# One MoE kernel: the last adapter split over two banks with early residual products, and the last sequences routed in three groups instead of two

## The chip, the cores and the metric

The kernel runs on one core of a Trainium2 chip. The metric is the device time of one execution in microseconds (us), as a median of several executions. TensorE (PE) does matrix products and transposes, VectorE (DVE) elementwise work and reductions, ScalarE (ACT) activations and copies, GpSimd (POOL) some small arithmetic and the indirect transfers, SyncE (SP) most plain transfers. Engines run their own instruction streams in order and meet only at semaphores.

## The reference

Eight sequences of 256 tokens with 256 channels go through two layers.

```python
x = x + ffn0(adapter0(x))       # adapter: x + relu(x W1 + b1) W2 + b2, then layer norm
                                # ffn0: quantised 256->1024, depthwise conv, silu, 1024->256
x = x + moe(adapter1(x))        # adapter1: x + relu(x Wd + bd) Wu + bu, then layer norm
# moe, per token: scores = sigmoid(xf @ router.T); s = scores + router_bias
#   4 groups of 4 experts; keep the 2 groups with the best sum of their two best
#   top 4 experts of those; weights = scores / their sum * 2.5
#   out = sum over the 4 of weight * (silu(xf Wg) * (xf Wu)) Wd
```

## The kernel before

**Two phases.** In the first, the eight sequences (b = 0 to 7, NB = 8) run as a software pipeline through adapter 0, the quantised feed-forward, adapter 1, layer norm and router. A tile is 128 tokens, so a sequence is two tiles. In the second, 79 expert tiles (TILES) of 128 routed rows each run one after the other in `steps`: transpose (`x_by_width`), gate and up product (`gate_and_up`), transpose (`hidden_by_width`), down product (`expert_out`), with ACT and DVE between. The first 24 (EARLY) hold rows of sequences 0 to 4 only, the rest need all sequences.

**The order is written by hand** for each engine; whatever stands behind a waiting instruction on its engine waits too. For the end of the first phase it is, in the kernel before:

- PE: `ffn_out(7, 1)`, `adapter1_in(7)` (transposes of xs into bank p_a), `adapter1_hidden(7)` (down projection, same bank), `normed_by_width(6)`, `logits(6)`, `adapter1_out(7)` (residual product with the identity at L708, bias product at L709, up projection at L710, twice), then `start_experts`: 14 filler products (`keep_clock`), `places(2)`, 6 fillers, `x_by_width(0)`. Then `steps(0, 1)`, `normed_by_width(7)`, `steps(1, 3)`, `logits(7)`, `steps(3, 8)`, `places(3)`, and the remaining steps.
- DVE: `adapter1_norm(6)`, `keep_logits(6)`, `group_sums(2)`, `adapter1_stats(7)`, `group_ranks(2)`, `top_experts(2)`, `choices(2)`, `weights(2)`, `destinations(2)`, `adapter1_norm(7)`, `steps(0, 2)` and on. The routing of the last group is spread over steps 2 to 8.
- ACT: `adapter1_x(7)`, `adapter1_relu(7)`, `normed_by_width(6)`, `scores(2)` (a sigmoid), copies of rows, then the tiles; `scores(3)` stands after `x_copy(4)` and ahead of `gate(3)`.
- POOL: `send(1, k)` (four indirect transfers for each tile of group 1), `rstd(6)` after three of them, the fourth, `rstd(7)` (inverse deviation for the last layer norm), then `send(2, 0..3)` and `send(3, 0..1)`, then `give_back` for every expert tile.
- SP: loads expert tiles (`load_tile`, L407) as soon as all sends of groups 0 and 1 have landed; 14 buffers (XR).

**Routing groups.** ROUTE cuts the sequences into groups that are routed together: (0,3), (3,5), (5,7), (7,8). For each, `scores`, `group_sums`, `group_ranks`, `top_experts`, `choices` (which writes mask_b), `weights` (s_route), the counting products `places` on PE (s_pre), and `destinations` (s_dest), which releases the sends. `scores(h)` waits for `weights(h - 1)`, since both use one buffer. `adapter1_norm(7)` on DVE reads p_a, and the PE's `normed_by_width(7)` waits for its xf. `x_by_width(1)` waits for group 2's destinations, because `places(2)` writes the second of the two banks that expert tiles are transposed into.

Of the kernel before, what the change touches and what calls it, by code (L numbers as in the profile page):

```python
# [14 lines left out]
P = 128  # L15
# [10 lines left out]
def build(nc, x, xT, id0, id1, l0_w1, l0_b1, l0_w2b2, l0_gamma, l0_beta, w1T, conv, w2T,  # L26
# [21 lines left out]
    ROUTE = [(0, 3), (3, 5), (5, 7), (7, 8)]  # L48
# [17 lines left out]
    with ExitStack() as ctx:  # L66
# [274 lines left out]

        def p_ad1(b):
            return p_a if b == NB - 1 else p_c

        def places_bank(h):
            if h < EARLY_GROUPS - 1:
                return p_tok
            return p_pair[1] if h == EARLY_GROUPS else p_a
# [108 lines left out]
        def _(pool):  # L457
# [88 lines left out]
            send(1, 3)  # L546
            rstd(NB - 1, mv_c, rstd_c, s_mvc, s_rsc)
            for k in range(4):
                send(2, k)
            for k in range(2):  # L550
                send(3, k)
            last_slot = pool.to_reg(TOK * TOP_K - 1)
# [15 lines left out]
        def _(pe):  # L568
# [108 lines left out]
            def adapter1_in(b):  # L677
# [3 lines left out]
                elif b < NB - 1:  # L681
                    pe.wait_ge(s_lg, b)
                else:
                    pe.wait_ge(s_deq, NB)
                    pe.wait_ge(s_dest, EARLY_GROUPS)
                for k in range(DK):
                    for j in range(TB):
                        ins = pe.transpose(p_ad1(b)[:, k * S + j * P:k * S + (j + 1) * P],
# [3 lines left out]
            def adapter1_hidden(b):  # L692
                pe.wait_ge(s_x1Te, b + 1)
                pe.wait_ge(s_p1[b % 2], N_P1 * seq(b))
                for k in range(DK):
                    ins = pe.matmul(p_ad1(b)[:, 0:S], wdn[b % 2][:, k, :], x1T[:, k, :], start=k == 0, stop=k == DK - 1)
                ins.then_inc(s_zk, 1)

            def adapter1_out(b):

                pe.wait_ge(s_zr, b + 1)
                if b < PE_BIAS:
                    pe.wait_ge(s_x1b, b + 1)
                for j in range(TB):
                    if b < PE_BIAS:
                        pe.matmul(p_ad1(b)[:, j * D:(j + 1) * D], ident[:], x1b[:, j, :], start=True, stop=False)
                    else:
                        pe.matmul(p_ad1(b)[:, j * D:(j + 1) * D], ident[:], xs[:, TB * b + j, :], start=True, stop=False)  # L708
                        pe.matmul(p_ad1(b)[:, j * D:(j + 1) * D], ones[0:1, :], bup[b % 2][0:1, :], start=False, stop=False)  # L709
                    ins = pe.matmul(p_ad1(b)[:, j * D:(j + 1) * D], zk[:, j * P:(j + 1) * P], wup[b % 2][:],  # L710
                                    start=False, stop=True)
                ins.then_inc(s_yk, 1)

            def normed_by_width(b):
                pe.wait_ge(s_xf, b + 1)
                if b == NB - 1:
                    pe.wait_ge(s_lg, b)
                for k in range(DK):
# [14 lines left out]
            def places(h):  # L733
# [5 lines left out]
                if h < EARLY_GROUPS - 1:  # L739
                    pe.wait_ge(s_x1, TB * p_tok_use["sequence"] + 1)  # L740
                    p_tok_use["places"] = h + 1
                elif h == EARLY_GROUPS:
                    pe.wait_ge(s_silu, NP * NB)
                else:
                    pe.wait_ge(s_deq, NB)
                    if h >= EARLY_GROUPS:
                        pe.wait_ge(s_xf, NB)
# [71 lines left out]
            ffn_out(NB - 1, 1)  # L819
            adapter1_in(NB - 1)  # L820
            adapter1_hidden(NB - 1)
            normed_by_width(NB - 2)
            logits(NB - 2)
            adapter1_out(NB - 1)
# [6 lines left out]
            def x_by_width(n):  # L831
                wait_loaded(pe, n)
                if n == 1:
                    pe.wait_ge(s_dest, EARLY_GROUPS + 1)
# [37 lines left out]
            def start_experts():  # L872
# [3 lines left out]
                keep_clock(p_pair[0][:, :], 14)  # L876
                places(2)
                keep_clock(p_pair[0][:, :], 6)
                pe.wait_ge(s_dest, EARLY_GROUPS)
# [31 lines left out]
            steps(0, 1)  # L911
            normed_by_width(NB - 1)
# [3 lines left out]
            places(3)  # L916
# [16 lines left out]
        def _(act):  # L933
# [90 lines left out]
            def adapter1_x(b):  # L1024
                act.wait_ge(s_x1T, b + 1)
                copy(x1T[:].rearrange("p k t -> p (k t)"), p_ad1(b)[:, :]).then_inc(s_x1Te, 1)

            def adapter1_relu(b):
                act.wait_ge(s_zk, b + 1)
                act.activation(zk[:], p_ad1(b)[:, 0:S], ACT.Relu, bias=bdn[b % 2][:, 0:1]).then_inc(s_zr, 1)  # L1030
# [105 lines left out]
            hidden_integers(NB - 1, 1)  # L1136
            normed_rows(NB - 3, 0)
# [4 lines left out]
            scores(2)  # L1142
# [7 lines left out]
            scores(3)  # L1150
# [507 lines left out]
```

## Time and profile before

| what | value |
|---|---|
| time before, median of 3 runs | 369.75 us (369.39 to 371.92) |
| the profiled execution's own time | 370.94 us |
| its span in the trace | 369.1 us |
| PE busy | 330.7 us, 90% of the span |
| DVE busy | 271.6 us, 74% |
| ACT busy | 206.5 us, 56% |
| POOL busy | 176.7 us, 48% |

Times in the trace run from the start of the span. A timeline row has the start, the duration, the engine, the line, the operation, what it writes and reads, and how many instructions are merged in it; in brackets the idle time before it and who ended it. A row of stretches has the stretch, its length, the busy time and instruction count of the engines asked for, the granted clock of TensorE (1.00 is 2.4 GHz, 0.50 is 1.2 GHz), the busy share of the DMA engines and GB/s. With all engines the order is PE, PE weight load, DVE, ACT, POOL.

### The profile page before, as it was taken

To read this page: it belongs to the slowest core of one execution; us is meant where nothing else is said; L and a number is where in the kernel's file an instruction comes from. 1 tells how busy PE (TensorE), PEld (TensorE's weight loads), DVE (VectorE), ACT (ScalarE), POOL (GpSimd) and SP (SyncE) were. 2 spreads that over 40 slices of the span, in tenths; PEclk is the share of its full clock that TensorE was granted. 3 is DMA by queue.
4 is the path that set the end of the run, shared out by engine and by line. 5 is a ranking of instruction groups with operands and counts; after the bars stand their busy time and mean duration, and the time that the engine had idled before them with its cause. 6 is when DMAs were issued, how large, how long until landed. Compare 5 with 4: busy or idle time off the path is not lost.

```text
span 369.1 us, 7448 instructions
## 1 busy us (share of the span) xinstructions
PE 330.7 (90%) x1906; PEld 249.6 (68%) x1906; DVE 271.6 (74%) x887; ACT 206.5 (56%) x421; POOL 176.7 (48%) x220
## 2 busy tenths in 40 slices
PE   8977798999996939979887978999999999999994
PEld 3543676868685738866554466878888888888841
DVE  1489899999999999899952655783456556555596
ACT  1558778778789736994554057555544444443301
POOL 4510001212121038786774157777777777655630
PEclk9988999999999976999995698999999999999999
DMA  6635367757554006273272635898855554679696
GB/s 218 206 89 91 110 135 251 219 103 240 145 202 72 0 8 137 88 149 111 91 154 71 189 96 139 213 236 237 277 185 153 170 150 134 193 216 365 238 358 227
DMA packets 56119, 61.53 MB, mean 167 GB/s; under 512 B 10754, under 2 KB 51213, under 8 KB 56080
## 3 DMA queue, kind: packets, MB, share of 16 engines
q1 hardware_dynamic: 47440, 41.83, 43.4%
q0 software_dynamic: 6864, 16.86, 13.0%
q10 hardware_dynamic: 1776, 2.38, 1.9%
q8 instruction: 17, 0.28, 0.3%
q14 instruction: 22, 0.18, 0.2%
HBM read 39.85 MB, written 23.15 MB: 171 GB/s over the span
## 4 chain that ended last, share of the span: by engine, by line
PE 50%; DVE 32%; issue 7%; POOL 5%; ACT 4%; DVEq 0%; ACTq 0%; POOLq 0%
PE p_tok L847 18%; PE p_tok L869 9%; PE p_pair L838 5%; DVE cb L1255 4%; PE p_tok L571 3%; POOL sent L527 3%; DVE cb L1260 2%; DVE gb L1244 2%; DVE q L1269 2%; DVE ya L1208 2%; DVE ya L1204 2%; DVE yk L1204 2%; DVE bn_c L1196 1%; DVE bn_a L1196 1%; DVE q L1229 1%
## 5 line engine op out<-in xcount | busy, mean ns | idle before, releaser
L847 PE MATMUL p_tok<-gate_up,x1T 128*128 x316 | 82.2, 383 | 0.0
L527 POOL DMA_INDIRECT sent<-rows,dest x64 | 63.9, 998 | 29.0 <-issue 18.0
L1478 DVE SCALAR_TENSOR_TENSOR ya<-zk,act,p_tok 128x128 f32<-128x128 f32 x79 | 27.4, 347 | 52.9 <-ACT zk L1060 51.7
L847 PEld LDWEIGHTS p_tok<-gate_up,x1T 128*128 128x128 f32 x316 | 54.6, 193 | 4.2
L935 ACT ACTIVATE x1T<-p_pair 128x256 f32<-128x256 f32 x79 | 30.2, 383 | 39.4 <-PE p_pair L838 39.4
L869 PE MATMUL p_tok<-down,za 128*128 x158 | 48.4, 388 | 0.0
L1060 ACT ACTIVATE zk<-p_tok 128x128 f32<-128x128 f32 x79 | 22.0, 278 | 35.4 <-PE p_tok L847 35.4
L558 POOL DMA_INDIRECT done<-zb,home x31 | 30.9, 997 | 10.9 <-issue 5.5
L838 PE MATMUL p_pair<-ident,act 128*128 128x128 f32 x158 | 30.6, 276 | 1.5 <-DVE dest L1407 1.5
L869 PEld LDWEIGHTS p_tok<-down,za 128*128 128x128 f32 x158 | 24.1, 192 | 6.9 <-issue 1.0
L838 PEld LDWEIGHTS p_pair<-ident,act 128*128 128x128 f32 x158 | 22.3, 143 | 9.5 <-issue 1.9
L506 POOL TENSOR_SCALAR rstd_c<-mv_c 128x2 f32<-128x2 f32 x8 | 2.6, 326 | 52.0 <-DVE mv_c L1199 52.0
L954 ACT ACTIVATE cb<-gb,convs 128x256 f32<-128x256 f32 x48 | 26.1, 593 | 2.1 <-DVE gb L1244 1.6
L1255 DVE SCALAR_TENSOR_TENSOR cb<-gb,convs,cb 128x256 f32<-128x256 f32 x48 | 23.1, 522 | 0.3 <-ACT cb L954 0.3
L506 POOL TENSOR_SCALAR rstd_a<-mv_a 128x2 f32<-128x2 f32 x8 | 2.6, 330 | 41.8 <-DVE mv_a L1199 41.8
L1244 DVE TENSOR_TENSOR gb<-p_pair,deq_bc 128x512 f32<-128x512 f32 x32 | 22.0, 687 | 0.9 <-PE p_pair L632 0.7
L643 PE MATMUL p_pair<-gb,diag 128*128 128x256 f32 x96 | 22.4, 382 | 0.0
L1260 DVE SCALAR_TENSOR_TENSOR cb<-gb,convs,cb 128x256 f32<-128x256 f32 x48 | 22.4, 507 | 0.0
L632 PE MATMUL p_pair<-qT,ternary 128*128 128x256 bf16 x128 | 21.4, 299 | 1.0 <-ACT act L971 0.9
L974 ACT ACTIVATE act<-cb 128x512 f32<-128x512 f32 x24 | 15.0, 626 | 12.8 <-DVE cb L1260 12.8
L1269 DVE TENSOR_REDUCE q<-p_tok 128x1 f32<-128x1024 f32 x16 | 19.4, 1215 | 0.1
L643 PEld LDWEIGHTS p_pair<-gb,diag 128*128 128x128 f32 x96 | 17.6, 189 | 2.2
(275 smaller groups left out, 739.8 us busy)
## 6 DMA issues: line engine op xcount, KB each, us to landing
act<-sent SPq DMA_DIRECT2D x79, 129.0 KB, 2.5
gate_up<-in_gate_upT SPq DMA_DIRECT2D x4, 1024.0 KB, 6.8
rows<-done SPq DMA_DIRECT2D x8, 512.0 KB, 7.1
sent<-pad SPq DMA_DIRECT2D x17, 129.0 KB, 5.2
ga<-in_l_gamma SPq DMA_DIRECT2D x16, 128.0 KB, 3.2
be<-in_l_beta SPq DMA_DIRECT2D x16, 128.0 KB, 4.5
down<-in_downT SPq DMA_DIRECT2D x4, 512.0 KB, 7.7
xTb<-in_xT SPq DMA_DIRECT2D x7, 256.0 KB, 3.0
```

What stands on the lines that cost most here:

```text
L527: pool.indirect_dma_start(out=sent[:, :], in_=rows[:, t % RT, c, :], in_offset=None, out_offset=bass.IndirectOffsetOnAxis(ap=dest[:, t, c: ...
L558: pool.indirect_dma_start(out=done[:, :], in_=yr[n % YR], in_offset=None, out_offset=bass.IndirectOffsetOnAxis(ap=home[:, n % YR:n % YR + ...
L643: ins = pe.matmul(p_pair[m % 2][:, c * S:(c + 1) * S], diag[:, PE_PAIRS.index(p), c, k, :], gb[m % 2][:, c, k:k + S], start=k == 0, stop=k ...
L838: ins = pe.transpose(p_pair[n % 2][:, k * P:(k + 1) * P], xr[n % XR][:, k * P:(k + 1) * P], ident[:])
L847: ins = pe.matmul(p_tok[:, n % 2 * 512:n % 2 * 512 + 2 * HI], xTe[n % 2][:, k, :], gate_up[:, bass.ds(e, 1), k, :], start=k == 0, stop=k = ...
L869: pe.matmul(y_place(n), hTe[n % 2], down[:, bass.ds(e, 1), :], start=True, stop=True).then_inc(e_y, 1)
L935: return act.activation(o, i_, ACT.Copy)
L1244: dve.tensor_tensor(gb[m % 2][:, :, 1:S + 1], p_pair[m % 2][:, :].rearrange("p (c t) -> p c t", c=2), deq_bc[b % 2][:].rearrange("p (a t) ...
L1255: marks.append(mark(dve.scalar_tensor_tensor(cb[m % 2][:, c, :], gb[m % 2][:, c, 0:S], convs[:, ch, 0:1], cb[m % 2][:, c, :], ALU.mult, AL ...
L1260: ins = dve.scalar_tensor_tensor(cb[m % 2][:, c, :], gb[m % 2][:, c, 2:S + 2], convs[:, ch, 2:3], cb[m % 2][:, c, :], ALU.mult, ALU.add)
L1269: link(dve.tensor_reduce(q[:, 0, :], p_tok[:, j * F:(j + 1) * F], AX_X, ALU.max, apply_absolute_value=True))
L1478: dve.scalar_tensor_tensor(he[n % 2], sg[n % 2], xr[n % XR][:, D + 1:D + 2], p_tok[:, n % 2 * 512 + HI:n % 2 * 512 + 2 * HI], ALU.mult, AL ...
```

## The change

- ROUTE becomes (0,3), (3,5), (5,6), (6,7), (7,8): the old group 2 is split in two, and the last group becomes group 4.
- `adapter1_in(7)` and `adapter1_hidden(7)` use bank p_pair[1], so p_a can already take the residual and bias products of sequence 7 (`adapter1_base`), half 0 ahead of the hidden product and half 1 behind it. The up projections (`adapter1_up`) follow around `logits(6)`.
- On DVE, routing of sequence 5 (new group 2) is spread among the residuals, statistics and norm of sequence 6; only its weights and destinations stand behind `keep_logits(6)`. New group 3 (sequence 6) is routed whole between there and `adapter1_norm(7)`.
- `places(2)` moves ahead of the fillers (bank p_pair[0]), `places(3)` goes behind `steps(0, 1)` and ahead of `normed_by_width(7)` (bank p_c), which waits for its destinations. Fillers: 2 before `adapter1_in(7)`, 16 in `start_experts`, none between.
- On POOL, `send(2, 0)` goes ahead of `rstd(7)`.

```diff
@@ -45,7 +45,7 @@
     ROW = sent.shape[1]
     REGION = TOK + P
 
-    ROUTE = [(0, 3), (3, 5), (5, 7), (7, 8)]
+    ROUTE = [(0, 3), (3, 5), (5, 6), (6, 7), (7, 8)]
     GT = max(TB * (hi - lo) for lo, hi in ROUTE)
 
 
@@ -339,13 +339,18 @@
         def p_ad(b):
             return p_c if b == 1 else p_a
 
+        def p_ad1_in(b):
+            return p_pair[1] if b == NB - 1 else p_c
+
         def p_ad1(b):
             return p_a if b == NB - 1 else p_c
 
         def places_bank(h):
             if h < EARLY_GROUPS - 1:
                 return p_tok
-            return p_pair[1] if h == EARLY_GROUPS else p_a
+            if h == len(ROUTE) - 1 or h < EARLY_GROUPS:
+                return p_a
+            return p_pair[0] if h == EARLY_GROUPS else p_c
 
         block = ctx.enter_context(nc.Block())
 
@@ -544,11 +549,13 @@
                 send(1, k)
             rstd(NB - 2, mv_c, rstd_c, s_mvc, s_rsc)
             send(1, 3)
+            send(2, 0)
             rstd(NB - 1, mv_c, rstd_c, s_mvc, s_rsc)
-            for k in range(4):
-                send(2, k)
+            send(2, 1)
             for k in range(2):
                 send(3, k)
+            for k in range(2):
+                send(4, k)
             last_slot = pool.to_reg(TOK * TOP_K - 1)
 
             def give_back(n):
@@ -681,11 +688,10 @@
                 elif b < NB - 1:
                     pe.wait_ge(s_lg, b)
                 else:
-                    pe.wait_ge(s_deq, NB)
-                    pe.wait_ge(s_dest, EARLY_GROUPS)
+                    pe.wait_ge(s_silu, NP * NB)
                 for k in range(DK):
                     for j in range(TB):
-                        ins = pe.transpose(p_ad1(b)[:, k * S + j * P:k * S + (j + 1) * P],
+                        ins = pe.transpose(p_ad1_in(b)[:, k * S + j * P:k * S + (j + 1) * P],
                                            xs[:, TB * b + j, k * P:(k + 1) * P], ident[:])
                 ins.then_inc(s_x1T, 1)
 
@@ -693,28 +699,42 @@
                 pe.wait_ge(s_x1Te, b + 1)
                 pe.wait_ge(s_p1[b % 2], N_P1 * seq(b))
                 for k in range(DK):
-                    ins = pe.matmul(p_ad1(b)[:, 0:S], wdn[b % 2][:, k, :], x1T[:, k, :], start=k == 0, stop=k == DK - 1)
+                    ins = pe.matmul(p_ad1_in(b)[:, 0:S], wdn[b % 2][:, k, :], x1T[:, k, :], start=k == 0, stop=k == DK - 1)
                 ins.then_inc(s_zk, 1)
 
-            def adapter1_out(b):
-
-                pe.wait_ge(s_zr, b + 1)
+            def adapter1_base(b, j):
                 if b < PE_BIAS:
                     pe.wait_ge(s_x1b, b + 1)
+                    pe.matmul(p_ad1(b)[:, j * D:(j + 1) * D], ident[:], x1b[:, j, :], start=True, stop=False)
+                else:
+                    pe.wait_ge(s_p1[b % 2], N_P1 * seq(b))
+                    if b == NB - 1:
+                        pe.wait_ge(s_deq, NB)
+                        pe.wait_ge(s_dest, EARLY_GROUPS)
+                    pe.matmul(p_ad1(b)[:, j * D:(j + 1) * D], ident[:], xs[:, TB * b + j, :],
+                              start=j == 0 or b < NB - 1, stop=False, skip_group_check=b == NB - 1 and j == 1)
+                    pe.matmul(p_ad1(b)[:, j * D:(j + 1) * D], ones[0:1, :], bup[b % 2][0:1, :], start=False, stop=False,
+                              skip_group_check=b == NB - 1 and j == 1)
+
+            def adapter1_up(b, j):
+                pe.wait_ge(s_zr, b + 1)
+                ins = pe.matmul(p_ad1(b)[:, j * D:(j + 1) * D], zk[:, j * P:(j + 1) * P], wup[b % 2][:],
+                                start=False, stop=True, skip_group_check=b == NB - 1 and j == 1)
+                if j == TB - 1:
+                    ins.then_inc(s_yk, 1)
+
+            def adapter1_out(b):
+
+                pe.wait_ge(s_zr, b + 1)
                 for j in range(TB):
-                    if b < PE_BIAS:
-                        pe.matmul(p_ad1(b)[:, j * D:(j + 1) * D], ident[:], x1b[:, j, :], start=True, stop=False)
-                    else:
-                        pe.matmul(p_ad1(b)[:, j * D:(j + 1) * D], ident[:], xs[:, TB * b + j, :], start=True, stop=False)
-                        pe.matmul(p_ad1(b)[:, j * D:(j + 1) * D], ones[0:1, :], bup[b % 2][0:1, :], start=False, stop=False)
-                    ins = pe.matmul(p_ad1(b)[:, j * D:(j + 1) * D], zk[:, j * P:(j + 1) * P], wup[b % 2][:],
-                                    start=False, stop=True)
-                ins.then_inc(s_yk, 1)
+                    adapter1_base(b, j)
+                    adapter1_up(b, j)
 
             def normed_by_width(b):
                 pe.wait_ge(s_xf, b + 1)
                 if b == NB - 1:
                     pe.wait_ge(s_lg, b)
+                    pe.wait_ge(s_dest, len(ROUTE) - 1)
                 for k in range(DK):
                     for j in range(TB):
                         ins = pe.transpose(p_c[:, k * S + j * P:k * S + (j + 1) * P], xf[:, j, k * P:(k + 1) * P], ident[:])
@@ -739,12 +759,14 @@
                 if h < EARLY_GROUPS - 1:
                     pe.wait_ge(s_x1, TB * p_tok_use["sequence"] + 1)
                     p_tok_use["places"] = h + 1
+                elif h < EARLY_GROUPS:
+                    pe.wait_ge(s_deq, NB)
+                elif h == len(ROUTE) - 1:
+                    pe.wait_ge(s_xf, NB)
                 elif h == EARLY_GROUPS:
                     pe.wait_ge(s_silu, NP * NB)
                 else:
-                    pe.wait_ge(s_deq, NB)
-                    if h >= EARLY_GROUPS:
-                        pe.wait_ge(s_xf, NB)
+                    pe.wait_ge(s_lg, NB - 1)
                 pe.matmul(out_[:, 0:n * E], before[:], mask_b[:, lo:hi, :], start=True, stop=False,
                           skip_group_check=True)
                 for t in range(hi - 1):
@@ -817,11 +839,16 @@
             ffn_out(NB - 1, 0)
             adapter1_out(NB - 2)
             ffn_out(NB - 1, 1)
+            keep_clock(p_tok[:, 512:1024], 2)
             adapter1_in(NB - 1)
+            adapter1_base(NB - 1, 0)
             adapter1_hidden(NB - 1)
+            adapter1_base(NB - 1, 1)
             normed_by_width(NB - 2)
+            adapter1_up(NB - 1, 0)
             logits(NB - 2)
-            adapter1_out(NB - 1)
+            adapter1_up(NB - 1, 1)
+            places(2)
             tile_expert = {}
 
             def experts(first):
@@ -831,7 +858,7 @@
             def x_by_width(n):
                 wait_loaded(pe, n)
                 if n == 1:
-                    pe.wait_ge(s_dest, EARLY_GROUPS + 1)
+                    pe.wait_ge(s_zr, NB)
                 if n >= 2:
                     pe.wait_ge(e_xTc, n - 1)
                 for k in range(DK):
@@ -873,10 +900,8 @@
                 pe.wait_ge(s_ew, 2 * (NB - 4) * 16)
                 pe.wait_ge(s_table, 1)
                 experts(0)
-                keep_clock(p_pair[0][:, :], 14)
-                places(2)
-                keep_clock(p_pair[0][:, :], 6)
-                pe.wait_ge(s_dest, EARLY_GROUPS)
+                keep_clock(p_tok[:, 512:1024], 16)
+                pe.wait_ge(s_dest, EARLY_GROUPS + 1)
                 pe.wait_ge(s_x1, TB * NB)
                 x_by_width(0)
 
@@ -909,11 +934,12 @@
 
             start_experts()
             steps(0, 1)
+            places(3)
             normed_by_width(NB - 1)
             steps(1, 3)
             logits(NB - 1)
             steps(3, 8)
-            places(3)
+            places(4)
             steps(8, TILES + 2)
 
             pe.wait_ge(e_h, TILES)
@@ -1023,11 +1049,11 @@
 
             def adapter1_x(b):
                 act.wait_ge(s_x1T, b + 1)
-                copy(x1T[:].rearrange("p k t -> p (k t)"), p_ad1(b)[:, :]).then_inc(s_x1Te, 1)
+                copy(x1T[:].rearrange("p k t -> p (k t)"), p_ad1_in(b)[:, :]).then_inc(s_x1Te, 1)
 
             def adapter1_relu(b):
                 act.wait_ge(s_zk, b + 1)
-                act.activation(zk[:], p_ad1(b)[:, 0:S], ACT.Relu, bias=bdn[b % 2][:, 0:1]).then_inc(s_zr, 1)
+                act.activation(zk[:], p_ad1_in(b)[:, 0:S], ACT.Relu, bias=bdn[b % 2][:, 0:1]).then_inc(s_zr, 1)
 
             def normed_by_width(b):
                 act.wait_ge(s_xfT, b + 1)
@@ -1134,12 +1160,13 @@
             hidden_integers(NB - 1, 0)
             adapter1_relu(NB - 2)
             hidden_integers(NB - 1, 1)
+            scores(2)
             normed_rows(NB - 3, 0)
             normed_rows(NB - 3, 1)
             adapter1_x(NB - 1)
             adapter1_relu(NB - 1)
             normed_by_width(NB - 2)
-            scores(2)
+            scores(3)
             normed_rows(NB - 2, 0)
             normed_rows(NB - 2, 1)
             x_copy(0)
@@ -1147,7 +1174,7 @@
             normed_by_width(NB - 1)
             steps(1, 3)
             x_copy(4)
-            scores(3)
+            scores(4)
             gate(3)
             out_copy(1)
             steps(4, 5)
@@ -1554,32 +1581,38 @@
             list_rows(False)
             list_taken()
             hidden_residual(NB - 1, 0)
+            group_sums(2)
             adapter1_stats(NB - 2)
             hidden_residual(NB - 1, 1)
+            group_ranks(2)
             adapter1_norm(NB - 2)
-            keep_logits(NB - 2)
-            group_sums(2)
-            adapter1_stats(NB - 1)
-            group_ranks(2)
             top_experts(2)
             choices(2)
+            keep_logits(NB - 2)
             weights(2)
             destinations(2)
+            group_sums(3)
+            adapter1_stats(NB - 1)
+            group_ranks(3)
+            top_experts(3)
+            choices(3)
+            weights(3)
+            destinations(3)
             adapter1_norm(NB - 1)
             steps(0, 2)
             keep_logits(NB - 1)
             steps(2, 3)
-            group_sums(3)
+            group_sums(4)
             steps(3, 4)
-            group_ranks(3)
+            group_ranks(4)
             steps(4, 5)
-            top_experts(3)
+            top_experts(4)
             steps(5, 6)
-            choices(3)
+            choices(4)
             steps(6, 7)
-            weights(3)
+            weights(4)
             steps(7, 8)
-            destinations(3)
+            destinations(4)
             steps(8, 10)
             list_sizes(True)
             steps(10, 11)
```

## Rows read from the trace of the kernel before

**Rows 1.** Stretches, all engines: before the tiles, and tiles in full run

```profile
195.40:209.00 13.60, 12.91 (x33) 7.07 (x34) 4.20 (x25) 4.03 (x5) 3.62 (x5) 0.50 0.51 146
...
240.00:340.00 100.00, 100.00 (x548) 83.65 (x548) 56.96 (x240) 44.23 (x136) 72.57 (x74) 1.00 0.71 208
```

**Rows 2.** Timeline of PE, end of the first phase

```profile
171.99 6.20 PE L571 MATMUL p_pair<-ones_b 128*128 128x512 bf16 x28
...
180.92 1.04 PE L729 MATMUL p_c<-router,xfT 128*128 128x16 f32 x8
...
186.63 0.60 PE L708 MATMUL p_c<-xs,ident 128*128 128x256 f32 x2
...
187.78 0.70 PE L710 MATMUL p_c<-wup,zk 128*128 128x256 f32 x2
...
191.67 0.66 PE L688 MATMUL p_a<-ident,xs 128*128 128x128 f32 x4 [0.63 <-DVE xs L1276]
...
193.01 1.13 PE L696 MATMUL p_a<-x1T,wdn 128*128 128x256 f32 x4 [0.69 <-ACT x1T L935]
...
195.37 1.12 PE L720 MATMUL p_c<-ident,xf 128*128 128x128 f32 x4 [1.22 <-DVE xf L1208]
...
197.17 1.89 PE L729 MATMUL p_c<-router,xfT 128*128 128x16 f32 x8 [0.69 <-ACT xfT L935]
```

**Rows 3.** Stretches of DVE: statistics of 7, routing of group 2, norm of 7

```profile
205.64:206.60 0.96, 0.92 (x4) 0.50 0.89 258
...
206.60:214.18 7.58, 6.93 (x40) 0.84 0.41 110
...
214.18:216.00 1.82, 1.76 (x5) 1.00 0.00 0
```

**Rows 4.** Timeline of ACT: last adapter's copy; table load of the last scores

```profile
192.36 0.60 ACT L935 ACTIVATE x1T<-p_a 128x512 f32<-128x512 f32 x1 [3.27 <-PE p_a L688]
...
221.19 1.28 ACT L1048 ACT_TABLE_LOAD   x1
```

**Rows 5.** Timeline of DVE: second half of the norm of sequence 6

```profile
194.43 0.88 DVE L1208 SCALAR_TENSOR_TENSOR xf<-yk,rstd_c,be 128x256 f32<-128x256 f32 x2
```

**Rows 6.** Stretches of DVE: the last group's routing, two tiles, in six parts

```profile
222.75:223.73 0.98, 0.86 (x6) 1.00 0.57 211
...
224.92:225.89 0.97, 0.85 (x6) 1.00 0.38 136
...
226.44:227.85 1.41, 1.26 (x11) 0.50 0.74 160
...
229.05:229.75 0.70, 0.65 (x3) 0.68 0.27 88
...
231.56:233.15 1.59, 1.42 (x11) 1.00 0.56 61
...
233.67:235.00 1.33, 1.23 (x10) 1.00 0.67 210
```

**Rows 7.** Timeline of POOL: an inverse deviation and a send

```profile
192.76 0.72 POOL L507 TENSOR_TENSOR rstd_c<-rstd_c,half 128x2 f32<-128x2 f32 x1
...
197.72 0.96 POOL L527 DMA_INDIRECT sent<-rows,dest  x1 [0.30 <-issue]
```

**Rows 8.** SP: first tile loads in time; tile loads grouped, median to landing

```profile
201.46 0.86 SPq L407 DMA_DIRECT2D act<-sent  x2
...
act<-sent SPq DMA_DIRECT2D x24, 129.0 KB, 2.5
```

**Rows 9.** Stretches, all engines: two waits of PE, and after the second

```profile
191.00:195.30 4.30, 1.82 (x9) 1.10 (x8) 2.36 (x7) 1.07 (x2) 3.38 (x6) 1.00 0.23 82
...
223.40:225.15 1.75, 0.00 (x1) 0.03 (x1) 1.04 (x8) 1.61 (x5) 1.35 (x2) 1.00 0.34 126
...
226.10:229.40 3.30, 3.30 (x11) 2.55 (x10) 2.44 (x18) 2.06 (x5) 2.69 (x3) 0.50 0.69 200
```

**Rows 10.** Stretch of PE: from the last norm to the last logits

```profile
216.00:220.50 4.50, 4.47 (x30) 1.00 0.49 148
```

More of the change, by code:

```diff
@@ L695, in adapter1_hidden @@
                 for k in range(DK):
-                    ins = pe.matmul(p_ad1(b)[:, 0:S], wdn[b % 2][:, k, :], x1T[:, k, :], start=k == 0, stop=k == DK - 1)
+                    ins = pe.matmul(p_ad1_in(b)[:, 0:S], wdn[b % 2][:, k, :], x1T[:, k, :], start=k == 0, stop=k == DK - 1)
                 ins.then_inc(s_zk, 1)
+            def adapter1_base(b, j):
+                if b < PE_BIAS:
+                    pe.wait_ge(s_x1b, b + 1)
+                    pe.matmul(p_ad1(b)[:, j * D:(j + 1) * D], ident[:], x1b[:, j, :], start=True, stop=False)
[8 more added lines that the diff above has]
+                              skip_group_check=b == NB - 1 and j == 1)
@@ L699, in adapter1_out @@
+            def adapter1_up(b, j):
[4 more added lines that the diff above has]
+                    ins.then_inc(s_yk, 1)
             def adapter1_out(b):
                 pe.wait_ge(s_zr, b + 1)
-                if b < PE_BIAS:
-                    pe.wait_ge(s_x1b, b + 1)
@@ L704, in adapter1_out @@
                 for j in range(TB):
-                    if b < PE_BIAS:
-                        pe.matmul(p_ad1(b)[:, j * D:(j + 1) * D], ident[:], x1b[:, j, :], start=True, stop=False)
-                    else:
-                        pe.matmul(p_ad1(b)[:, j * D:(j + 1) * D], ident[:], xs[:, TB * b + j, :], start=True, stop=False)
-                        pe.matmul(p_ad1(b)[:, j * D:(j + 1) * D], ones[0:1, :], bup[b % 2][0:1, :], start=False, stop=False)
-                    ins = pe.matmul(p_ad1(b)[:, j * D:(j + 1) * D], zk[:, j * P:(j + 1) * P], wup[b % 2][:],
-                                    start=False, stop=True)
```

## The prediction

> **What bounds the kernel now.** I read first the busy time by stretches. From 240 to 340 us PE is busy 100 of 100 us at the full clock with 548 products, nine to a tile, so 1.64 us a tile [rows 1]. There nothing but PE counts, and the change touches nothing of it. What it can win, it wins before: by how much earlier the tiles come into their full run, the end comes earlier. The same view shows the stage before in another state: from 195.4 to 209 us PE is busy 12.91 of 13.6 us, but at half its clock.
>
> Second, the timeline of PE, to see who waits for whom in that stage [rows 2]. The last adapter's transposes run at 191.67, its hidden product at 193.01 after 0.69 us of idle time, `normed_by_width(6)` at 195.37 after 1.22 us more. There the clock falls: the same four transposes take 0.66 us at 191.67 and 1.12 us at 195.37, and the logits take 1.04 us for sequence 5 and 1.89 us for sequence 6. The logits of 6 end at 199.06, and then PE has all of `adapter1_out(7)` to do.
>
> Third, DVE by stretches [rows 3]. It takes up the statistics of sequence 7 at 205.64, when that adapter is out. The rest of group 2's routing follows from 206.60 to 214.18, one piece of 7.58 us, and then `adapter1_norm(7)`, to 216.00. PE stands ready for this norm before: its `normed_by_width(7)` is the second gate of the tile phase, behind the first tile's gate product. So the chain that sets the start of the full run is logits(6), adapter 7 on PE, routing and norm on DVE, 216.0 us. From here on the order on every engine is the same in both kernels except for names, so my sum is the new time of this event, and then what the clock makes of the tiles behind it.
>
> **The change, step by step.**
>
> *PE before the logits of 6.* `adapter1_in(7)` starts as before, with the last residual, at 191.67, and ends at 192.33. Half 0's residual and bias follow at once: at the full clock they took 1.15 us (from 186.63 to 187.78) [rows 2]: to 193.5. They fill the wait for ACT's copy (192.36 to 192.96) [rows 4] and push the hidden product, 1.13 us, from 193.01 to 193.5, so to 194.6. Half 1's base goes to 195.75. The xf of sequence 6 is there at 195.31 [rows 5], as before, since its norm waits for POOL's `rstd(6)`, whose place doesn't change. Its transposes take 0.66 us if the clock holds: 196.4; copy 0.60: 197.0, up projection 0 in its shadow; logits 1.04: 198.05. Before it was 199.06. The price of moving the bank is nothing: p_pair[1] is free once the last silu is done, and the two new fillers lie in the wait for DVE's residual, ended at 191.67.
>
> *DVE.* Sequence 5 is now its own group. Its logits are kept ahead of the first tile lists, so its sums, ranks, experts and choices need nothing of sequence 6. Its sigmoid is put on ACT ahead of rows of sequence 5: ACT had 3.27 us of idle time before the copy at 192.36, and a table load takes 1.28 us [rows 4]. Its four parts lie in DVE's waits for the adapter and for `rstd(6)`, and, for experts and choices (1.41 + 0.70 us), between the end of the norm of 6 at 195.31 and the logits at 198.05, where 2.74 us are free. I cost them at nothing; without that cover they'd be 4.06 us. The prices are those of the last group, which has the same two tiles: sums 0.98, ranks 0.97, experts 1.41, choices 0.70, weights 1.6, destinations 1.33 of which 0.16 are counts that only the last group copies, so 1.17 [rows 6]. The choices of group 2 are done by 197.5, so `places(2)` can follow up projection 1 and is done when `weights(2)` is.
>
> From 198.05 DVE has then: keeping the logits 0.2, `weights(2)` 1.6, `destinations(2)` 1.2 (201.05), `group_sums(3)` 1.0, statistics of 7 0.96 [rows 3], `group_ranks(3)` 1.0, `top_experts(3)` 1.4, `choices(3)` 0.7, `weights(3)` 1.6, `destinations(3)` 1.2, norm of 7 1.8. Sum 12.65, so xf of 7 at 210.7. Before, it was 216.0 − 199.1 = 16.9 us from the logits. The gain of this event is 5.3 us: 1.0 from earlier logits, 4.3 from a shorter way behind them. The adapter, out at about 198.6 and no more at 205.6, no longer lies on it; the price is two routings of two tiles in place of one of four.
>
> *Waits that the change adds.* `scores(3)` waits for `weights(2)`, 199.85, and ends under `destinations(2)`. POOL: `send(2, 0)` starts at 201.1 and now stands ahead of `rstd(7)`. Four sends take 4 × 1.26 = 5.05 us (0.96 and a gap of 0.30 each), the deviation twice 0.72 at most [rows 7]: ready at 207.6, needed at 208.9. Cost nothing, with 1.3 us to spare; beyond that each microsecond counts in full. `places(3)` on PE stands behind gate product 0, which needs tiles 0 and 1. SP loads them at 201.46 and 201.98, since all sends of groups 0 and 1 have landed, and a load took a median of 2.5 us [rows 8]: tile 1 at 204.5, gate product 0 to about 206.3, `places(3)` under `weights(3)`. The load's start doesn't change; the first tile could be transposed at 204 where it was at 212.5, but this gains nothing by itself, as PE then stands before the norm of 7.
>
> *The late work.* The routing of the last group, its sends and its lists come behind the same tile steps as before and shift with them. The eight sends of sequence 6 end near 223, before the last group's destinations, as before.
>
> **What gives some of it back: the clock.** The 16 fillers take 3.5 us (28 of them took 6.20) [rows 2] behind `places(2)`, so they end near 202.6. From there to 210.7 PE has only tile 0's work and `places(3)`, some 2 us; from about 207 to 210.7 nothing. Before, fillers lay in this wait. The trace shows the price of waits: after 1.82 us of work in 4.3 us (191.0 to 195.3) [rows 9] the clock is half for 13.6 us [rows 1], and after an idle 1.75 us (223.40 to 225.15) it is half for 3.3 us, in which 11 products cost what takes half of it otherwise [rows 9]. So I expect PE's stage behind the norm of 7 at half clock at first. That stage is PE's: 4.47 us busy of 4.50 from 216.0 to 220.5 [rows 10]. Bounds: a stretch of 3.3 us at half costs 1.65 us; all of the stage at half costs 4.5 us. I take 2.2 us, from 4.4 us at half, nearer to the short one, since it is the one made of tile work. The Trainium skill, TensorE: Matmul & The Clock Gate, Part 1, says that the default state is throttled and activity releases the throttle; this speaks against moving the fillers away from this wait. By that rule the trace agrees, with the two stretches at 0.50; were the array released all along, the sum would be lower by the 2.2 us that I take for it.
>
> Against it stands the second fall at 226.1, which costs 1.65 us before. It follows ACT's load for `scores(last)` (1.28 us) [rows 4] and one back. PE that is slower just before has less idle time there, so the fall may be gone. Cost between 0 and −1.65; I take −0.6.
>
> **Sum.** −5.3 + 2.2 − 0.6 = −3.7. The profiled execution took 370.94 us (span 369.1 and 1.84 around it); it becomes 367.2. The median of the runs shown is 369.75, 1.19 less, so 366.05 if they have the same falls of the clock. That the profiled one is slower suggests that some of the others lack the second fall, and with it what I credit for it; I take 0.25 off the gain: **366.3 us**.
>
> **Rivals.**
> *The clock is cheap* (0.17): PE's stage behind the norm loses 1.65 us or less and the second fall is gone: −5.3 + 1.65 − 1.65 = −5.3, 364.4. For it: 1.65 is the measured price of a short stretch. Against: the wait ahead is twice as long as the one before 225.
> *The clock is dear* (0.18): all of the stage at half, 4.5 us, no second fall to save: −0.8, 368.9. For it: 13.6 us at half after 191 to 195.
> *The early products don't do their work* (0.12): the clock falls at 195 anyway. Then transposes, logits and up projection lose 0.5 + 0.85 + 0.6, all ahead of `keep_logits(6)`: −5.3 + 1.95 = −3.35 for the event, −1.8 in the end: 368.0.
> *Slower than before* (0.04): `places(3)` behind the tile loads. Loads of tiles and `send(2, 0)` now run at once. Gate product 0 ends some 1.8 us after tile 1 has landed, and `places(3)` has to be done by about 207.7. If the tile lands later than about 205, each microsecond goes into the norm of 7. It decides from 3.7 us more, a landing at 208.7, 6.7 us after its issue. Two microseconds beyond, 371.7. Against it: a median landing of 2.5 us under the same traffic of 24 loads and sends.
>
> **How the numbers follow.** My own case has 0.49, 365.3 to 367.4. A measurement of this kernel can tell about 1% from no change, here 3.7 us or 366.05. Faster by more than that is a bit under half of my case (0.24), nearly all of the cheap clock (0.17), and little of the others (0.03): 0.44. Slower by over 1%: most of the last rival, 0.03. Within 1%: 0.53. The range takes in the cheap and the dear clock: 363.9 to 369.1.
>
> **What would show it.** PE's timeline: logits of 6 ending at 198.05 with a full clock; 199 or later and half is the third rival. DVE: one unbroken piece from there to xf of 7 at 210.7. POOL: the last inverse deviation done before 208.9, else `send(2, 0)` costs time. The granted clock from 207 to 217: it should fall and come back once. From then on tiles at 1.64 us, and the first load of the last group's scores about 3 us earlier than 221.19. I'm wrong if a stage of `adapter1_norm(7)`'s chain takes longer for lack of an input, or if the tiles don't keep the distance of this event.

## The result, and the profile after

| | before | changed |
|---|---|---|
| median | 371.55 us (20 runs, 369.03 to 373.58) | 369.2 us (20 runs, 368.07 to 371.22) |
| profiled execution, its span | 370.94, 369.1 us | 370.35, 368.5 us |

The ratio of the changed kernel to the one before is 0.9956, with a 95% interval of 0.9936 to 0.9976: 0.44% faster, 1.6 us, with 0.9 to 2.4 by the interval; the medians are 2.35 us apart, inside it. An execution over 1.5% above the fastest of its kernel is left out of a ratio, none here, but three of twelve in e2 below. I had forecast 3.45 us off 369.75 and a range up to 369.1, so the kernel is faster, but by the ratio by less than half of what I said, and the median lies just above the range.

PE's timeline of the changed kernel, from the last adapter's transposes to the fifth tile:

```profile
193.83 0.66 PE L694 MATMUL p_pair<-ident,xs 128*128 128x128 f32 x4 [0.26 <-DVE xs L1303]
194.32 0.60 PE L714 MATMUL p_a<-xs,ident 128*128 128x256 f32 x2
...
197.59 0.66 PE L740 MATMUL p_c<-ident,xf 128*128 128x128 f32 x4
...
198.94 1.06 PE L749 MATMUL p_c<-router,xfT 128*128 128x16 f32 x8 [0.25 <-ACT xfT L961]
...
200.71 3.61 PE L578 MATMUL p_tok<-ones_b 128*128 128x512 bf16 x16
205.66 0.41 PE L865 MATMUL p_pair<-ident,act 128*128 128x128 f32 x2 [1.33 <-DMA act<-sent]
206.63 0.44 PE L865 MATMUL p_pair<-ident,act 128*128 128x128 f32 x2 [0.57 <-DMA act<-sent]
206.91 1.56 PE L874 MATMUL p_tok<-gate_up,x1T 128*128 x4
...
208.34 0.49 PE L774 MATMUL p_c<-mask_b,ones_b 128*128 128x32 bf16 x13
212.62 1.11 PE L740 MATMUL p_c<-ident,xf 128*128 128x128 f32 x4 [3.79 <-DVE xf L1235]
...
213.95 1.91 PE L874 MATMUL p_tok<-gate_up,x1T 128*128 x4
...
224.28 0.41 PE L887 MATMUL p_tok<-ident,ya 128*128 128x128 f32 x1 [2.10 <-DVE za L1515]
...
232.84 1.03 PE L874 MATMUL p_tok<-gate_up,x1T 128*128 x4
```

The transposes start at 193.83 us and not at 191.67 [rows 2], though nearly nothing ahead of them was changed (two fillers, and `scores(2)` and `group_sums(2)` on ACT and DVE): most of the 2.16 us are a difference of the execution, since the kernel before, profiled again, has them at 193.78. All distances below are therefore from these transposes. The logits of 6 run at 198.94, 5.1 us behind the transposes (5.5 before), in 1.06 us and not 1.89; further profiles of the kernel before, below, have 1.06 us too.

DVE's timeline of the changed kernel, which answers to [rows 3]: it keeps the logits, takes up the statistics of 7, and ends the norm at 212.56:

```profile
200.04 0.19 DVE L1321 COPY lg<-p_c 128x32 f32<-128x32 f32 x1 [0.52 <-PE p_c L749]
...
203.94 0.76 DVE L1223 BATCH_NORM_STATS2 bn_c<-p_a 128x6 f32<-128x256 f32 x2
...
211.68 0.88 DVE L1235 SCALAR_TENSOR_TENSOR xf<-yk,rstd_c,be 128x256 f32<-128x256 f32 x2
```

POOL's timeline of the changed kernel, which answers to [rows 7]:

```profile
208.42 0.72 POOL L512 TENSOR_TENSOR rstd_c<-rstd_c,half 128x2 f32<-128x2 f32 x1
```

The inverse deviation is done at 209.14, the norm starts at 210.77: `send(2, 0)` ahead of it costs nothing. Xf of 7 comes 18.7 us behind the transposes, where it was 24.3 (191.67 to 215.97). The gain of this event is 5.6 us.

Stretches of all engines in the changed kernel, which answer to [rows 1], [rows 9] and [rows 10]:

```profile
208.85:212.60 3.75, 0.00 (x0) 0.00 (x0) 3.51 (x17) 0.23 (x1) 2.95 (x4) 0.50 0.95 280
212.60:217.60 5.00, 4.98 (x17) 4.28 (x18) 0.89 (x5) 1.53 (x4) 3.78 (x5) 0.51 0.66 213
217.80:222.10 4.30, 4.30 (x27) 3.46 (x25) 1.22 (x8) 3.14 (x6) 3.14 (x4) 1.00 0.54 151
222.20:224.25 2.05, 0.00 (x0) 0.00 (x1) 1.04 (x8) 1.59 (x5) 1.75 (x2) 1.00 0.38 133
224.30:227.60 3.30, 3.30 (x9) 2.49 (x10) 2.39 (x17) 1.60 (x3) 0.08 (x1) 0.50 0.43 120
240.00:340.00 100.00, 99.91 (x548) 83.50 (x547) 56.58 (x240) 44.18 (x137) 72.58 (x74) 1.00 0.69 208
```

PE is idle for 3.75 us before the norm's transposes and works at half clock for 5.0 us behind them: a gate product (L874) takes 1.91 us there and 1.03 at full clock. But the clock is at half from the start of that wait on. PE's stretches ahead of it show where it falls:

```profile
204.40:206.90 2.50, 0.68 (x4) 1.00 0.92 232
206.90:207.80 0.90, 0.90 (x5) 0.70 0.93 318
207.80:208.85 1.05, 1.03 (x16) 0.50 0.89 273
```

It falls inside gate product 0, which takes 1.56 us, behind 2.50 us in which PE waited for tile loads and was busy for 0.68. Behind the norm come the wait for ACT's table loads (2.05 us, 1.75 before), and 3.3 us at half, as before. From xf of 7 to gate product 8 it takes 20.3 us (212.56 to 232.84), where it was 17.6 (215.97 to 233.61): 2.6 us given back. The full run is the same, 548 products in 100 us.

### The profile page after: what moved, and what is told of

Its sections match the earlier page's. It is cut to its first block, busy times and chain, and to the rows that moved or that the text cites. A ratio compares the mean times of both kernels' runs of the same rounds, so it can differ in the third digit from the quotient of the medians.

```text
span 368.5 us, 7507 instructions
## 1 busy us (share of the span) xinstructions
PE 329.4 (89%) x1916; PEld 250.7 (68%) x1916; DVE 275.8 (75%) x919; ACT 206.6 (56%) x422; POOL 176.9 (48%) x220
## 4 chain that ended last, share of the span: by engine, by line
PE 52%; DVE 34%; issue 6%; ACT 5%; POOL 1%; DVEq 0%; ACTq 0%; POOLq 0%
PE p_tok L874 19%; PE p_tok L896 9%; PE p_pair L865 5%; DVE cb L1282 4%; PE p_tok L578 3%; DVE q L1296 3%; DVE cb L1287 2%; DVE gb L1271 2%; DVE ya L1235 2%; DVE bn_c L1223 2%; DVE ya L1231 2%; PE p_c L702 1%; DVE bn_a L1223 1%; DVE yk L1231 1%; DVE q L1256 1%
## 5 line engine op out<-in xcount | busy, mean ns | idle before, releaser
L874 PE MATMUL p_tok<-gate_up,x1T 128*128 x316 | 84.3, 391 | 0.0
L874 PEld LDWEIGHTS p_tok<-gate_up,x1T 128*128 128x128 f32 x316 | 55.7, 197 | 4.7 <-issue 0.2
L961 ACT ACTIVATE x1T<-p_pair 128x256 f32<-128x256 f32 (+1 forms) x80 | 30.8, 385 | 31.4 <-PE p_pair L865 29.6
L578 PE MATMUL p_tok<-ones_b 128*128 128x512 bf16 x75 | 19.7, 419 | 1.0 <-POOL ones_b L470 1.0
```

Of the source, the lines that this page charges most:

```text
L578: pe.matmul(bank, ones_b[:], ones_b[:].rearrange("p (a n) -> p a n", a=1).to_broadcast([P, 4, P]), start=True, stop=True)
L874: ins = pe.matmul(p_tok[:, n % 2 * 512:n % 2 * 512 + 2 * HI], xTe[n % 2][:, k, :], gate_up[:, bass.ds(e, 1), k, :], start=k == 0, stop=k = ...
L961: return act.activation(o, i_, ACT.Copy)
```

## The experiments

Two profiled executions are a thin base for 1.6 us. So I compare three distances: from the last adapter's transposes to xf of 7 (the routing chain), from there to the start of gate product 8 (the first tiles), and from the transposes to the end of the span. Clock and busy time of these stretches stand in the fences below.

| kernel | transposes at | chain | first tiles | to the end | ratio to before |
|---|---|---|---|---|---|
| before | 191.67 | 24.3 | 17.6 | 177.4 | |
| before, second profile | 193.78 | 22.4 | 16.2 | 174.4 | |
| before, third profile | 194.62 | 22.5 | 17.7 | 175.7 | |
| changed | 193.83 | 18.7 | 20.3 | 174.7 | 0.9956 |
| changed, second profile | 191.22 | 18.7 | 20.6 | 174.9 | |
| e1 adapter alone | 194.34 | 18.1 | 16.4 | 171.3 | 0.9859 |
| e3 fillers at the norm | 192.45 | 18.7 | 16.6 | 170.9 | 0.9891 |
| e4 fillers at the loads | 194.06 | 18.8 | 18.9 | 173.6 | 0.9936 |
| e5 both | 194.16 | 18.7 | 16.6 | 171.3 | 0.9896 |
| e7 no last sigmoid | 194.30 | 18.7 | 16.2 | 171.1 | 0.9869 |
| e8 adapter, fillers at the loads | 194.26 | 19.0 | 17.7 | 172.1 | 0.9844 |
| e9 adapter, fillers before places | 194.00 | 18.1 | 16.3 | 170.0 | 0.9834 |
| e10 adapter, both | 192.15 | 18.1 | 16.2 | 170.0 | 0.9799 |

**The parts apart.** e1 takes the kernel before and gives it the adapter's part alone.

```diff
+        def p_ad1_in(b):
+            return p_pair[1] if b == NB - 1 else p_c
...
+            keep_clock(p_tok[:, 512:1024], 2)
             adapter1_in(NB - 1)
+            adapter1_base(NB - 1, 0)
             adapter1_hidden(NB - 1)
+            adapter1_base(NB - 1, 1)
             normed_by_width(NB - 2)
+            adapter1_up(NB - 1, 0)
             logits(NB - 2)
-            adapter1_out(NB - 1)
+            adapter1_up(NB - 1, 1)
```

> The kernel before with the adapter's part of the change alone: bank p_pair[1] for its input, residual and bias products early, up projections around logits(6), two fillers; groups, places and fillers of the tile start as before. Theory A (the early adapter makes the gain, and routing in three groups only adds instructions to DVE's chain): logits(6) is kept 1 us earlier, the statistics of 7 need no wait, DVE goes on with 1.2 us of sums, 0.96 of statistics, 7.6 of routing, 1.8 of norm: xf of 7 about 11.8 us after the logits are kept, where the full change takes 12.5. PE's wait before it has the 14 fillers and 6 more, so the clock stays up behind it: ratio 0.985 to 0.992, faster than the full change. Theory B (one tile group more on the way is what made the gain, since routing of sequence 5 leaves the chain): ratio 0.997 or above.

Measured: ratio 0.9859 (0.9817 to 0.9901), inside what theory A said. DVE's timeline in e1:

```profile
200.55 0.19 DVE L1313 COPY lg<-p_c 128x32 f32<-128x32 f32 x1 [2.90 <-PE p_c L744]
...
202.16 0.76 DVE L1215 BATCH_NORM_STATS2 bn_c<-p_a 128x6 f32<-128x256 f32 x2
...
211.60 0.88 DVE L1227 SCALAR_TENSOR_TENSOR xf<-yk,rstd_c,be 128x256 f32<-128x256 f32 x2
```

From the logits to xf of 7 it is 11.9 us, in the changed kernel 12.5. Theory A holds: the adapter's part makes the gain of the chain by itself, and one routing of four tiles is 0.6 us shorter on DVE than the parts of two routings of two that are left there. The clock did fall in e1, for 3.4 us inside PE's wait ahead of `places(2)` and the fillers behind it, and was back at full for the first tiles.

e2 is the changed kernel with its adapter as before.

```diff
-            return p_pair[1] if b == NB - 1 else p_c
+            return p_a if b == NB - 1 else p_c
...
-            adapter1_base(NB - 1, 0)
             adapter1_hidden(NB - 1)
-            adapter1_base(NB - 1, 1)
             normed_by_width(NB - 2)
-            adapter1_up(NB - 1, 0)
             logits(NB - 2)
-            adapter1_up(NB - 1, 1)
+            adapter1_out(NB - 1)
```

> The changed kernel with its adapter part undone: the last adapter in one bank, all its products behind logits(6). The three groups stay. Theory A: the statistics of 7 wait for the adapter as before, some 7 us later than in the changed kernel, so that weights and destinations of group 2 are hidden, and ranks to destinations of group 3 (7.6 us less 0.9) and the norm follow: xf of 7 about 16 us after the logits are kept, 1 us better than before at most. Ratio 0.995 to 1.005. Theory B: 0.99 or below.

Measured: ratio 1.0076 (1.004 to 1.0112). Three groups by themselves cost 0.8%; theory A had said 1.005 at most, which the interval just takes in. Its only profile is of one of its longest executions, 377.37 us with a median of 374.9, so why it costs more than nothing stays open. Together the parts make 0.9956, so the routing part takes about 1% from the adapter's 1.4%: the ratio of 0.9956 to 0.9859 is 1.0098.

**The clock.** e3 puts fillers into PE's waits for the norm of 7, e4 into the wait for the table loads, e5 into both.

```diff
-                keep_clock(p_tok[:, 512:1024], 16)
+                keep_clock(p_tok[:, 512:1024], 22)
...
+            keep_clock(p_tok[:, 1536:2048], 4)
             places(3)
+            keep_clock(p_tok[:, 1536:2048], 17)
             normed_by_width(NB - 1)
```

> The changed kernel with filler products in PE's waits for the norm of 7: 22 in place of 16 ahead of tile 0, 4 ahead of places(3), 17 behind it. Theory clock (what was given back is the half clock behind the wait): PE shows full clock from 212 to 218, logits(7) end about 5 us after xf of 7 where it is 6.7 in the changed kernel; xf of 7 keeps its distance. Ratio 0.988 to 0.992 against before, 1.5 to 2 us under the changed kernel. Rival (DVE and ACT set this stage, not PE): the clock is full but the tiles don't come earlier, ratio 0.995 to 0.997; or the fillers are too many, and push places(3) or the norm's transposes: ratio 0.998 or more.

Measured: 0.9891 (0.9836 to 0.9945). The stretches of PE from the last residual to xf of 7 and from there to gate product 8, in the changed kernel:

```profile
193.30:212.60 19.30, 13.12 (x84) 0.86 0.57 171
212.60:232.80 20.20, 18.08 (x107) 0.79 0.45 134
```

The same two in e3:

```profile
191.90:211.20 19.30, 18.19 (x111) 1.00 0.54 166
211.20:227.70 16.50, 14.39 (x109) 1.00 0.56 164
```

The chain isn't touched, 18.7 us in both; the first tiles take 16.6 and not 20.3 us, all of it at the full clock. So in the traces 3.7 us of the change's gain were lost to the clock, the second fall among them, though e3 has no filler at that place. Why it stays away stays open: in the profile of before it came behind a stretch at full clock [rows 9, 10]. By the ratios the fillers are worth less: 0.9891 against 0.9956 is 0.65%, 2.4 us, and the two intervals just touch; e5 below, with the same fillers and 8 more, lies wholly under the changed kernel. Which of the three places for fillers is needed was not tested.

```diff
+                    if n == 4:
+                        keep_clock(p_a[:, :], 8)
                     if 1 <= n <= TILES:
                         hidden_by_width(n - 1)
```

> The changed kernel with 8 filler products (1.75 us at full clock) in PE's wait for ACT's two table loads around the last group's scores, before the fourth tile's hidden transpose. Theory: the clock doesn't fall behind that wait, 3.3 us at half become 1.65: ratio 0.990 to 0.993. Rival: the fall behind that wait is hidden by DVE and ACT, or happens in few executions: ratio as the changed kernel's, 0.994 to 0.998.

Measured: 0.9936 (0.9908 to 0.9964), first tiles 18.9 us; this set alone takes 1.4 us off in the trace, against 1.65 expected. The ratio is above the 0.990 to 0.993 of the theory and a hair under the rival's 0.994, and the interval doesn't part it from the changed kernel.

> The changed kernel with both sets of filler products: in PE's waits for the norm of 7 and in the wait for ACT's table loads. Seen so far from the last residual to gate product 8: 42.5 us before, 39.5 changed, 35.8 and 38.2 with one set each. Theory clock (each set removes its own stretch at half): about 34.3 to 35.8 us to gate product 8, ratio 0.985 to 0.990. Rival (the second fall is already gone with the first set in): nothing over the first set alone, 35.8 us.

Measured: 0.9896 (0.9863 to 0.9928), first tiles 16.6 us as in e3. The rival holds: where the first stretch is at full clock already, the second set has nothing to win.

e7 leaves the last group's sigmoid out and copies the logits instead.

```diff
-                act.activation(score[:, 0:hi - lo, :], lg[:, lo:hi, :], ACT.Sigmoid).then_inc(s_score, 1)
+                act.activation(score[:, 0:hi - lo, :], lg[:, lo:hi, :], ACT.Copy if h == len(ROUTE) - 1 else ACT.Sigmoid).then_inc(s_score, 1)
```

> The changed kernel with a copy in place of the last group's sigmoid, so that ACT loads no table among the tiles; the choice of experts for sequence 7 is then another, and the output differs there. It prices ACT's two loads of 1.28 us. Theory clock and loads: PE's wait of 2.1 us before the fourth hidden transpose goes, and with it the half clock that follows (3.3 us at half, 1.65): 3 to 3.7 us off the way from xf of 7 to gate product 8, which takes 20.3 us in the changed kernel; ratio 0.986 to 0.990. Rival (only the loads count, the clock behind them is hidden): 2 us or less.

Measured: 0.9869 (0.9834 to 0.9904), first tiles 16.2 us, 4.1 less than in the changed kernel; PE's stretch there still has a mean clock of 0.88:

```profile
213.00:229.20 16.20, 16.02 (x107) 0.88 0.61 175
```

PE has 16.02 us of work in 16.2: the wait is gone, and with it the fall behind it. What is left is the clock's first stretch. That one was 6.8 us long here by the granted clock, starting inside the wait for the norm, and 10.2 us in the changed kernel, starting ahead of it, so not all of the 4.1 us belong to the loads.

**Was the profile of before typical?**

> The kernel before, profiled once more, to see what in its trace changes from one execution to the next. If the clock's falls lie where the chip's own time puts them, the last residual moves by 1 to 3 us (it started at 191.2 us here and at 191.9 to 193.8 in five other traces whose code up to there is the same), and the way from there to the end (177.9 us) is 1 to 2 us shorter. If the profiled execution was typical, both are within 0.5 us.

> The kernel before, profiled a third time. From the last residual to the end it took 177.9 and 174.9 us in two executions; the first had two stretches at half clock (13.65 and 3.41 us), the second one (10.24 us). A third says which is usual: I expect 175 to 176.5.

PE's stretches in the second profile of before, again from the last residual to xf of 7 and on to gate product 8:

```profile
193.30:216.20 22.90, 18.11 (x74) 0.78 0.46 135
216.20:232.40 16.20, 14.39 (x108) 1.00 0.55 161
```

PE's timeline there, the adapter's products of sequence 6, the logits of 6, and the same products of sequence 7:

```profile
188.74 0.60 PE L708 MATMUL p_c<-xs,ident 128*128 128x256 f32 x2
...
191.57 0.70 PE L710 MATMUL p_c<-wup,zk 128*128 128x256 f32 x2
...
198.83 1.06 PE L729 MATMUL p_c<-router,xfT 128*128 128x16 f32 x8 [0.69 <-ACT xfT L935]
199.75 0.68 PE L708 MATMUL p_a<-xs,ident 128*128 128x256 f32 x2
...
204.56 1.22 PE L710 MATMUL p_a<-wup,zk 128*128 128x256 f32 x2
```

It was not. In both further executions the logits of 6 ran at full clock already (1.06 us), the clock fell only behind them, and the chain took 22.4 and 22.5 us instead of 24.3. In one of them there was no fall among the first tiles. Both ran to the end in 174.4 and 175.7 us from the transposes, the first in 177.4. The last residual moved by 2.1 us, as expected; the way from there to the end was 3.0 us shorter in the second profile, more than I had said, and 1.8 us in the third; from the last residual that one took 176.2 us, inside what I had said.

The same rows leave a rival open that no run tests. The adapter's six groups of products take 3.5 us for sequence 6, at full clock (188.74 to 192.27), and 6.0 us for sequence 7, mostly at half (199.75 to 205.78). My estimate from these: some 2.5 us of the 4.3 us that e1 takes off this chain of 22.4 could also be had by fillers that keep the clock up there, with no second bank and no new order.

> The changed kernel, profiled a second time. The first had 10.24 and 3.41 us at half clock behind the last residual and took 175.2 us from there to the end. If its wait for the norm of 7 makes the clock fall in every execution, it is 173.5 to 175.5 again, xf of 7 at 19.2 us behind the residual.

The changed kernel came out as in its first profile: chain 18.7, first tiles 20.6, to the end 174.9 us. The clock again fell ahead of the 4.0 us wait (0.52 from 205 to 206 us). Its stretches of PE, the wait, the work behind it, the wait for the loads, and what follows:

```profile
206.00:210.00 4.00, 0.00 (x0) 0.50 0.96 283
210.10:215.00 4.90, 4.90 (x17) 0.50 0.62 216
219.60:221.80 2.20, 0.15 (x1) 1.00 0.36 130
221.90:225.00 3.10, 3.10 (x9) 0.53 0.47 128
```

The means of the two sets, 175.8 and 174.8 us, differ by 1.0, about what the ratio says (1.6, with 0.9 to 2.4).

**A better version.** e8, e9 and e10 build on e1: fillers at the table loads (as in e4), fillers ahead of `places(2)`, and both.

```diff
-                keep_clock(p_pair[0][:, :], 14)
+                keep_clock(p_pair[0][:, :], 28)
```

> The adapter's part alone on the kernel before, with 8 fillers in the wait for ACT's table loads. In the trace of the adapter's part alone the clock did not fall behind that wait (gate product 8 at 35.0 us behind the last residual). If the fall comes in some executions only, the fillers narrow the spread and take up to 1 us off the median: ratio 0.982 to 0.987. If not, it is the same as without them, 0.986.

> The adapter's part alone, with 28 in place of 14 fillers ahead of places(2). In the two traces of the adapter's part PE waits 3.2 us there with nothing to do; the clock is half for 3.4 us behind it, once inside the wait and its fillers (harmless) and once in the first tiles (xf of 7 to gate product 8 in 17.7 us, not 16.4). Theory clock: no fall there in any execution, ratio 0.981 to 0.986, and the same or better than without (0.984 to 0.986). Rival: fillers that run at half clock push places(2), so the ratio is 0.988 or more.

> The same with 8 more fillers in the wait for ACT's table loads. Theory clock: no stretch at half from the last residual to the end, gate product 8 at 34.5 to 35 us behind it, ratio 0.980 to 0.985, the fastest of all. Rival: ACT's loads bound that stage whatever the clock, so it is the same as with the first set, within 0.2%.

Measured: 0.9844 (0.9809 to 0.988), 0.9834 (0.9791 to 0.9877), 0.9799 (0.9756 to 0.9842). In the trace of e8 PE still waits 3.24 us ahead of `places(2)`, and the clock is half at the start of the first tiles, 17.7 us for them. PE's timeline in e8:

```profile
208.08 0.20 PE L763 MATMUL p_pair<-mask_b,before 128*128 128x64 bf16 x1 [3.24 <-DVE mask_b L1375]
```

With the wait filled, e9 and e10 have the full clock all the way. The stretches of PE in e10, the same two as above:

```profile
191.70:210.30 18.60, 16.10 (x90) 1.00 0.45 137
210.30:226.50 16.20, 16.13 (x116) 1.00 0.60 174
```

e10 has the lowest ratio of the study, 2.0% under before and just under the 0.980 that I had said, and 363.85 us in the median. The intervals of e1 and of e8 to e10 overlap, and the traces of e9 and e10 both take 170.0 us from the transposes to the end, so what each set of fillers adds is not shown, and e10's rival, that the second set adds nothing, is not excluded. That e8 to e10 are faster than the changed kernel is shown, since their intervals end below 0.9936.

## Why the prediction was right or wrong

**The chain, right against its own profile.** I said xf of 7 would come 5.3 us earlier; it was 5.6. The terms hold: logits of 6 full clock, four parts of group 2 hidden, from the keeping of the logits to xf of 7 12.5 us where I had summed 12.65. The third rival (the clock falls anyway) and the one on the other side fall: gate product 0 waited for tile 1, but `places(3)` ended at 208.8, ahead of the 209.8 at which DVE reads it.

**The first failed step: the size of "what gives some of it back: the clock".** I took 2.2 us, from 4.4 us at half clock, and a credit of 0.6 for a second fall that might go, 1.6 together. The work was at half for 5.0 us, some 2.5 by the same sum, and the second fall stayed in both executions, so the credit is nothing. My reason for it, that a slower PE has less idle time there, was wrong: the wait was 2.05 us and not 1.75. The first tiles took 2.6 us longer than in the profile of before, 1.0 more than the sum, and the credit is 0.6 of that. Against the full clock (e3) the loss is 3.7 us. I had weighted the shortest stretch as "nearer", since it was made of tile work, but it followed a wait of 1.75 us, and this one follows 3.75 us, with the clock at half already in gate product 0, ahead of that wait. The length of the last wait alone doesn't settle it: 3.24 us in e1 and e8 came with 3.4 us at half, 3.28 us in e4 with 10.2. The Trainium skill, TensorE: Matmul & The Clock Gate, Part 1, has the array throttled by default and released by activity; e3 agrees, the same 19.3 us at a mean clock of 0.86 without and 1.00 with fillers. My dear-clock rival, 368.9 us, came nearest to the 369.2 measured, by luck: it was right to leave the second fall in, but it took 4.5 us for a stage at half clock that cost some 2.5, and its base was too low.

**The second failed step: the base.** I read a single execution as the kernel. Against the two other executions of before the chain gains 3.7 us, not 5.6. Most of the difference is my term of 1.0 us for earlier logits: in these two the logits of 6 ran at full clock without the change, so this term is nothing (in e2, with the old adapter, they took 1.89 us again). I took 0.25 off the gain for other executions; it should have been about 1.9. What I drew from the median, that the profiled execution was a slow one, was wrong too: the median of 20 is 371.55 us, above its 370.94. Its way behind the transposes was the longest of three, but they came 2 to 3 us earlier. And the 369.75 us of three runs from which I forecast were 1.8 us low by themselves, which is the larger part of the 2.9 us between 366.3 and 369.2.

**What I did not look for: a cheaper part.** I priced the change as one, and wrote the new routing as a price inside the gain. The sum for the adapter alone, from the same rows (0.2 + 1.2 + 1.0 + 7.6 + 1.8 = 11.8), was smaller than the one for the whole, 12.65, and its fillers stayed where the wait is.

## What to carry to other kernels

When work is taken out of the way of a waiting PE, ask what PE does in the wait that is left: here one part of the change was worth 1.4%, and the other, which left PE idle for 1.3, 0.6 and 3.8 us without fillers and made the chain 0.6 us longer, took two thirds of it back, most of that through the clock. Price each part of a change by itself. And where a clock can fall, one profile isn't the kernel: compare distances between the same two events, and take a second profile before you add up tenths.

## What was not expected of the hardware

Behind nearly the same code, PE reached the last adapter's transposes at 191.2 to 194.6 us in the thirteen traces of the table, and at 191.7 to 194.6 in the three of the kernel before alone. That spread of some 3 us is nearly twice the effect of the change. And the same wait has different effects: behind 1.75 us for the table loads the clock of the kernel before fell in its first profile and not in its second, and behind 2.1 us that of the changed kernel fell in both of its profiles, while in e3, whose last filler lies 7 us ahead of it, it did not.
